# Attention slots of a two-layer kernel reordered, with one exponential and one row maximum over two PSUM banks

### What is the reference?

```python
q, k, v = (proj(wq), proj(wk), proj(wv))          # (B, 32, T, 16), float32
q, k = _apply_rope(q, sin, cos), _apply_rope(k, sin, cos)
scores = jnp.einsum('bnth,bnsh->bnts', q, k) * (1.0 / math.sqrt(h))
scores = jnp.where(jnp.tril(jnp.ones((T, T), dtype=bool)), scores, -jnp.inf)
attn = jax.nn.softmax(scores, axis=-1)
out = jnp.einsum('bnts,bnsh->bnth', attn, v)
out = jnp.einsum('btc,dc->btd', out.transpose(0, 2, 1, 3).reshape(B, T, C), wo)
```

### What was edited?

A slot's TensorE order becomes first pass, its mask, scores, their mask. One exponential and one reduction cover both banks, so the semaphores `ex_d` and `mx_d` count half as far. `PT` has 16 places in place of 15. ScalarE's other work stands behind the exponential of a slot, and the vector engine's `weigh` behind the first reduction of a unit.

```diff
-        PT = sb("PT", [P, 15, L])
+        PT = sb("PT", [P, 16, L])
...
             def maxima(w, slot):
-                pe.wait_ge(mx_d, n)
+                pe.wait_ge(mx_d, n // 2)
...
             def scores(v, slot):
-                pe.wait_ge(ex_d, n)
+                pe.wait_ge(ex_d, n // 2)
...
             for v in range(NU):
                 for s in range(BK // 2):
-                    scores(v, s)
                     if v + 2 < NU:
                         maxima(v + 2, s)
+                        mask_maxima(s)
+                    scores(v, s)
                     mask_scores(s)
-                    if v + 2 < NU:
-                        mask_maxima(s)
...
         @block.scalar
-            def weigh(v, s):
-                n = BK * v + s
-                act.wait_ge(s2, n + 1)
-                if s % 5 == 0 and n >= 15:
+            def weigh(v, slot):
+                n = BK * v + 2 * slot
+                act.wait_ge(s2, n + 2)
+                if n >= 16:
                     act.wait_ge(pv, (n - 15) // BK + 1)
-                act.activation(PT[:, n % 15, :], p2[:, n % 2, :], ACT.Exp, scale=HD ** -0.5).then_inc(ex_d, 1)
+                act.activation(PT[:, n % 16:n % 16 + 2, :], p2[:], ACT.Exp, scale=HD ** -0.5).then_inc(ex_d, 1)
...
-                for s in range(BK):
+                for s in range(BK // 2):
                     weigh(v, s)
-                    if s == 5 and v + 1 < NU:
+                    if s == 2 and v + 1 < NU:
                         keep_rows(v + 1)
-                    if s == 6 and v:
+                    if s == 3 and v:
                         copy_values(v - 1)
-                    if s == 8 and v in split_in:
+                    if s == 4 and v in split_in:
                         for n in split_in[v]:
                             split_high(n)
...
         @block.vector
-            def reduce(w, s):
-                n = BK * w + s
-                dve.wait_ge(s1, n + 1)
+            def reduce(w, kind):
+                dve.wait_ge(s1, BK * w + 2 * kind + 2)
...
                 if kind == 4:
-                    dst, src = mx[:, w % 2, 1, o, :], src.rearrange("p (a c) -> p a c", c=2 * P)
+                    dst, src = mx[:, w % 2, 1], p1[:].rearrange("p o (a c) -> p o a c", c=2 * P)
                 elif kind % 2:
-                    dst, src = blk[:, w % 2, o, kind // 2, :], src.rearrange("p (a c) -> p a c", c=P)
+                    dst, src = blk[:, w % 2, :, kind // 2, :], p1[:].rearrange("p o (a c) -> p o a c", c=P)
                 else:
-                    dst = mx[:, w % 2, TH - 1, o, kind // 2:kind // 2 + 1]
+                    dst, src = mx[:, w % 2, TH - 1, :, kind // 2], p1[:]
                 dve.tensor_reduce(dst, src, AX.X, ALU.max).then_inc(mx_d, 1)
...
             for v in range(NU):
-                if v < NU - 1 and v + 1 not in weigh_late:
-                    weigh(v + 1)
-                for s in range(BK):
+                for s in range(BK // 2):
                     if v + 2 < NU:
                         reduce(v + 2, s)
-                    if s == 5 and v + 2 in weigh_late:
+                    if s == 0 and v < NU - 1 and v + 1 not in weigh_late:
+                        weigh(v + 1)
+                    if s == 2 and v + 2 in weigh_late:
                         weigh(v + 2)
-                    if v % 2 and v >= 3 and s in (3, 5, 7, 9):
-                        invert((v - 3) // 2, (s - 3) // 2)
+                    if v % 2 and v >= 3 and s:
+                        invert((v - 3) // 2, s - 1)
```

More of the change, by code:

```diff
@@ L2459, in values @@
                 if j == 0:
-                    pe.wait_ge(ex_d, BK * (v + 1))
+                    pe.wait_ge(ex_d, BK // 2 * (v + 1))
                     pe.wait_ge(oT_d, v)
@@ L2464, in values @@
                     last = pe.matmul(po[32 * c:32 * c + 32, j * P:L], V1[:, v // UB * TH + j, v % UB * HU + c, :],
-                                     PT[:, (BK * v + s) % 15, at:at + L - j * P],
+                                     PT[:, (BK * v + s) % 16, at:at + L - j * P],
                                      start=(j == 0), stop=(j == TH - 1), skip_group_check=True)
@@ L2504, in output @@
                     if k == 0:
-                        pe.wait_ge(mx_d, BK * NU)
+                        pe.wait_ge(mx_d, BK // 2 * NU)
                         pe.wait_ge(hg_d, N)
@@ L2517, in up @@
                 elif i < 3:
-                    pe.wait_ge(ex_d, BK * NU)
+                    pe.wait_ge(ex_d, BK // 2 * NU)
                 elif i == 3:
@@ L2628, in _ @@
             for v in range(NU):
-                for s in range(BK):
+                for s in range(BK // 2):
                     weigh(v, s)
-                    if s == 2 and v % 2 == 0 and 4 <= v < OUT0 + 1:
+                    if s == 1 and v % 2 == 0 and 4 <= v < OUT0 + 1:
                         high((v - 4) // 2)
-                    if s == 2 and v == OUT0 + 2:
+                    if s == 1 and v == OUT0 + 2:
                         high(KD)
-                    if s == 2 and v == OUT0 + 3:
+                    if s == 1 and v == OUT0 + 3:
                         high(KD + 1)
-                    if s == 5 and v + 1 < NU:
+                    if s == 2 and v + 1 < NU:
                         keep_rows(v + 1)
-                    if s == 6 and v:
+                    if s == 3 and v:
                         copy_values(v - 1)
-                    if s == 8 and v in split_in:
+                    if s == 4 and v in split_in:
                         for n in split_in[v]:
                             split_high(n)
[L2644 to L2648, removed]
+                    if v >= NU - 2 and s < 4:
+                        high_h(0, 4 * (v - NU + 2) + s)
+                    if v in (OUT0, OUT0 + 1) and s >= 3:
+                        copy_output(2 * (v - OUT0) + s - 3)
             copy_values(NU - 1)
@@ L2736, in _ @@
         def _(dve):
-            def reduce(w, s):
-                n = BK * w + s
-                dve.wait_ge(s1, n + 1)
-                if s == 0 and w >= 2:
+            def reduce(w, kind):
+                dve.wait_ge(s1, BK * w + 2 * kind + 2)
+                if kind == 0 and w >= 2:
                     dve.wait_ge(part_d, 4 * (w - 1))
-                src = p1[:, n % 2, :]
-                o, kind = s % 2, s // 2
                 if kind == 4:
-                    dst, src = mx[:, w % 2, 1, o, :], src.rearrange("p (a c) -> p a c", c=2 * P)
+                    dst, src = mx[:, w % 2, 1], p1[:].rearrange("p o (a c) -> p o a c", c=2 * P)
                 elif kind % 2:
-                    dst, src = blk[:, w % 2, o, kind // 2, :], src.rearrange("p (a c) -> p a c", c=P)
+                    dst, src = blk[:, w % 2, :, kind // 2, :], p1[:].rearrange("p o (a c) -> p o a c", c=P)
                 else:
-                    dst = mx[:, w % 2, TH - 1, o, kind // 2:kind // 2 + 1]
+                    dst, src = mx[:, w % 2, TH - 1, :, kind // 2], p1[:]
                 dve.tensor_reduce(dst, src, AX.X, ALU.max).then_inc(mx_d, 1)
             def combine(w):
-                dve.wait_ge(mx_d, BK * (w + 1))
+                dve.wait_ge(mx_d, BK // 2 * (w + 1))
                 dve.tensor_reduce(mx[:, w % 2, 2], blk[:, w % 2, :, :, 1:4], AX.X, ALU.max).then_inc(cm_d, 1)
```

### Where does the old version spend its time?

One profiled execution on the slowest core, in us unless ns is written; L12 is line 12 of the kernel. 1 busy time (PEld: TensorE's weight loads), 2 busy tenths in 40 slices (PEclk: granted clock), 3 DMA queues, 4 the chain that ended last, 5 costly groups with the idle time before them and its releaser, 6 DMA issues. The chain is left out here.

```text
span 1523.4 us, 25175 instructions
## 1 busy us (share of the span) xinstructions
PE 1422.3 (93%) x8344; PEld 1071.1 (70%) x8344; DVE 1146.7 (75%) x1570; ACT 614.4 (40%) x1082; POOL 743.4 (49%) x666
## 2 busy tenths in 40 slices
PE   4799999999999999999999988999989989988998
PEld 3578877877887788788778766777756645445557
DVE  4798897898888988988988876455767666666652
ACT  4344434433443433444434322454442224555551
POOL 3166667567666766666685572322746100222240
PEclk8899999999999999999999998999989989999999
DMA  5234232333333323333323116798455544564222
GB/s 188 84 98 120 90 130 92 97 104 107 86 116 117 103 78 115 111 109 96 117 90 102 65 42 227 271 411 304 138 182 196 170 134 128 155 156 138 80 89 84
DMA packets 89844, 202.79 MB, mean 133 GB/s; under 512 B 13752, under 2 KB 15416, under 8 KB 89512
## 3 DMA queue, kind: packets, MB, share of 16 engines
q1 hardware_dynamic: 86008, 189.50, 39.0%
q0 software_dynamic: 3760, 12.32, 2.5%
HBM read 169.29 MB, written 36.19 MB: 135 GB/s over the span
## 5 line engine op out<-in xcount | busy, mean ns | idle before, releaser
L929 DVE SCALAR_TENSOR_TENSOR ss_cv<-ss_pp,ss_cpar,ss_cv 128x511 f32<-128x511 f32 (+2 forms) x288 | 214.5, 747 | 28.1 <-ACT ss_cv L779 20.7
L949 DVE TENSOR_TENSOR_SCAN ss_Lm<-ss_daz,ss_id 128x1024 f32<-128x1024 f32 x64 | 196.7, 3074 | 0.4
L72 PE MATMUL ss_pp<-xT,wx 128*128 128x512 f32 x384 | 160.0, 417 | 13.2 <-PEq L61 8.9
L73 PE MATMUL ss_pp<-xT,wx 128*128 128x512 f32 x384 | 151.5, 395 | 0.0
L74 PE MATMUL ss_pp<-xT,wx 128*128 128x512 f32 x384 | 151.0, 393 | 0.0
L2584 ACT ACTIVATE fi_PT<-fi_p 128x512 f32<-128x512 f32 x160 | 89.9, 596 | 108.0 <-PE fi_p L2402 108.0
L1097 POOL TENSOR_TENSOR ss_CD<-ss_din,ss_Cc 128x1024 f32<-128x1024 f32 x48 | 119.9, 2499 | 21.6 <-ACT ss_Cc L799 21.6
L1124 POOL TENSOR_TENSOR ss_rstd<-ss_var,ss_half 128x1 f32<-128x1 f32 x64 | 67.4, 1053 | 117.6 <-DVE ss_var L1008 117.1
L1111 POOL TENSOR_TENSOR ss_z<-ss_zf,ss_z 128x512 fp32r<-128x512 f32 x64 | 102.5, 1601 | 28.4 <-ACT ss_z L845 28.3
L72 PE MATMUL ss_pt<-ss_wo,ss_z 128*128 128x512 f32 x256 | 107.7, 421 | 2.3 <-POOL ss_z L1111 2.3
L779 ACT ACTIVATE ss_cv<-ss_pp,ss_cpar 128x512 f32<-128x512 f32 x96 | 74.0, 771 | 87.1 <-PE ss_pp L74 87.1
(11 more groups left out here) (387 smaller groups left out, 3586.5 us busy)
## 6 DMA issues: line engine op xcount, KB each, us to landing
ss_daz<-daz_dram SPq DMA_DIRECT2D x64, 512.0 KB, 3.8
ss_stage<-w_pieces SPq DMA_DIRECT2D x102, 256.0 KB
ss_din<-din_dram SPq DMA_DIRECT2D x48, 512.0 KB, 5.4
mo_raw_gu<-w_gu SPq DMA_DIRECT2D x34, 512.0 KB, 5.6
mo_raw_dn<-w_dn SPq DMA_DIRECT2D x35, 256.0 KB, 7.4
y_dram<-x SPq DMA_DIRECT2D x31, 256.0 KB, 6.5
QK<-q_stack SPq DMA_DIRECT2D x32, 192.0 KB, 4.3
QK<-k_stack SPq DMA_DIRECT2D x32, 192.0 KB, 5.7
```

The source lines that it names most:

```text
L72: pe.matmul(out, lhs[0], rhs[0], start=start, stop=False)
L73: pe.matmul(out, lhs[0], rhs[1], start=False, stop=False)
L929: dve.scalar_tensor_tensor(cv[:, m % 2, i:], pp[:, m % 2, :L - i], cpar[:, m, KC - 1 - i:KC - i], cv[:, m % 2, i:], ALU.mult, ALU.add).the ...
L949: dve.tensor_tensor_scan(Lm[:, j % 2, :], daz[:, j % 2, :], id8[:].rearrange("p h t -> p (h t)"), 0.0, ALU.mult, ALU.add).then_inc(scan, 1)
```

### What were the times without the change?

| | |
|---|---|
| time, median of 3 runs | 1528.06 us (1521.36 to 1530.63) |
| profiled execution, its own time | 1525.58 us |
| its span | 1523.4 us |
| TensorE matmuls busy, whole span | 1422.3 us (93%) |
| vector engine busy | 1146.7 us (75%) |
| ScalarE busy | 614.4 us (40%) |
| attention slots: first maxima, first scores, last scores | 1217.5, 1241.2, 1463.7 us |

### What did the forecast say?

The prediction took a loop between TensorE and ScalarE to bound the attention slots: 21.7 us of exponential waits removed, less 5 for reductions and 2 for packed rows, about 15 us gained, giving 1513 us (1503 to 1527).

### What happened to the run time?

Slower: a run takes 0.68% more time than it did.

| | before | after |
|---|---|---|
| time, median of 4 runs | 1527.10 us (1521.36 to 1530.63) | 1539.47 us (1530.74 to 1555.21) |
| ratio, 95% interval | | 1.0068 (1.0045 to 1.0092) |
| profiled execution, its own time | 1525.58 us | 1530.74 us |
| its span | 1523.4 us | 1529.0 us |
| mean granted clock of TensorE in it | 0.975 | 0.974 |

The change made the kernel slower, by 0.7% or about 10 us. The highest run, 1555.2 us at a granted clock of 0.954, was a slow one and is not in the ratio. The profiled execution is the fastest of the changed kernel's runs, so the two traces differ by only 5.6 us of span; two other runs took 1536.8 us at a clock of 0.969 and 1542.1 us at 0.965.

What follows compares the result with a forecast made beforehand.

Steps and rivals of the forecast that it cites:

- TensorE's own 1.97 us then hides it: Attention slots: the TensorE-ScalarE loop shrinks to 1.9 to 2.1 us, so TensorE's own 1.97 us of work covers it.
- The removed wait: Attention slots: most of the 21.7 us that TensorE's matmuls idle until the exponentials end should go.
- Waits for the reductions: Attention slots: maxima, now ahead of scores, wait for one reduction of both banks; 0.07 us in each of 70 slots, 5 us.
- The packed rows: Vector engine: reciprocals' waits for their packed rows, 12.7 us in all before, come under more pressure in shorter units; 2 us.
- The prediction's stated way to a slower kernel: Attention slots: vector-engine holds (reciprocals, packed-row waits) now stop scores too, costing 25 to 30 us against 21.7; 1534 us.

### Why was the prediction wrong?

The prediction said faster, 1513 us, and the kernel became slower, 1539.5 us in the median.

**The cause of the outcome.** The new order makes TensorE's own work longer by as much as the removed waits had cost. It interleaves two kinds of matmul. Scores and first pass run as pairs on the two 64-row halves of the array (48 or 51 rows each), masks on all 128 rows. Before, a slot ran both kinds of score matmuls and then four masks together. After, it ran first pass, two masks, scores, two masks. With no idle time in either, the same twelve matmuls took 1.44 us in place of 1.15, and in the slots with eight such matmuls 1.30 us in place of 1.00. That is 0.29 us in each slot that has a first pass, and 14 of the 16 units have one in all their five slots: 70 slots, or 20 us. The new order alone, with the old reads, took 1538.2 us (ratio 1.0075, 1.0052 to 1.0099). The whole change with only its masks put side by side again took 1528.1 us (1.0002, 0.9986 to 1.0019). That the cost is in the alternation and not in adding to a bank just written is shown by a run with both masks together and the scores' mask directly behind the scores: 1.15 us again.

The masks are bfloat16 and all the rest float32, so the type alternates as well. The traces tell the two apart for the way back to 64 rows. From the last mask to the second full-height float32 matmul behind it (L72, L73) pass 0.34 us, no more than the usual steps of 0.11 and 0.23 us, so the change of type alone costs nothing. From the last mask to the second pair of 64-row matmuls of 128 columns pass 0.37 us, where the usual steps are 0.11 and 0.06; from a full-height float32 matmul to that second pair 0.49 us, where they are 0.23 and 0.06. So going back to 64 rows costs 0.20 us, with the type changed or not. The other 0.10 us, for the way out of 64 rows, always comes with the change to bfloat16 here, and no run separates them.

The Trainium skill, in TensorEngine Tiling (Array Packing), section Key Properties, says "Changing tiling mode (not just tile) drains the TensorE". The traces agree with it: each of the two groups of score matmuls takes 0.10 us more when it stands alone between full-height work, and the four masks take 0.10 us more in two groups (0.32 and 0.15 against 0.36 us).

The 20 us alone bring the kernel back to where it was, or 2 us above. In the profiled execution the score slots took 229.6 us against 222.3, and the rest of these 7.3 us stands mostly where the granted clock was at or near 0.50: the first unit took 17.0 us against 13.0, and the unit with index 11 took 1.6 us more than in the kernel with the new order alone.

**"TensorE's own 1.97 us then hides it": the step that failed.** The prediction held that TensorE's own work in a slot stays 1.97 us and becomes the bound once the wait for exponentials is gone. The 1.97 us were read from a slot in the old order and carried into the new one. In the changed kernel this work takes about 0.3 us more: in a slot of that shape, 1.34 us in place of 1.03 from the first score matmul to the other work. The sum had a term for removed idle time and two for new waits, and none for the length of TensorE's own stream.

**The removed wait: right in size.** The prediction had most of the 21.7 us that TensorE waited for exponentials go; 3.6 us were left, so 18 of them went. The new order does most of this without any merged read: alone it left 8.2 us. The exponential over both banks was estimated at 1.0 us and took 1.02. But the 20 us of stream filled the hole: over units 1 to 9 the kernel took 121.9 us against 122.7, and in unit 12, where TensorE had had no waits to remove, it lost 1.46 us.

**Waits for the reductions, priced at 5 us: too high for the changed kernel, where they were 1.9 us.** That they were so low is no merit of the order. TensorE itself had become the slower side. With the masks side by side, the stream short again and the reduction starting late, that wait was 18.7 us.

**The packed rows, priced at 2 us: about right.** Every second unit's reciprocals wait for rows that a DMA brings. The third slot of units 3, 5, 7 and 9 was 0.4 to 0.7 us longer than in even units, 2.2 us together. With the reciprocals one slot later this was gone, and the kernel was still 0.6% slower (1.0060, 1.0042 to 1.0077). The prediction's stated way to a slower kernel, 1534 us by vector-engine holds that stop the scores, came near the time by luck: that is not what happened.

**Not in the prediction: the clock at the opening.** TensorE's first unit of scores ran mostly at 0.50, 1.2 GHz, in the profiled execution and took 17.0 us against 13.0. Both kernels have stretches at 0.50 in the opening, after TensorE has waited for reductions between first-pass slots; where they fall differs from run to run. In the one trace of each, the first unit took 17.0 to 19.1 us in the three kernels with the new order, and 13.0 to 15.8 us in the five with the masks together. Of the kernels that were run several times, the one with its masks side by side had a median clock of 0.972 like the kernel before (0.972 and 0.973); the changed one and the other four had 0.969 or 0.970. That the changes themselves lower it is possible and not shown; no run here changed the opening alone.

**Why the merged reads alone bring nothing measurable.** In TensorE's old order they took 1528.8 us (1.0014, 0.9996 to 1.0032), though the score slots were 3.3 us shorter in the trace. That trace is of the fastest run. Part went to the packed rows: with later reciprocals it was 1524.1 us (0.9987, 0.9976 to 0.9997). The rest may lie with the clock, whose medians were 0.969 and 0.970 against 0.972 and 0.973 for the kernel before: a difference of 0.003 can cost up to 4.6 us, an estimate. How much goes to each is open, since the intervals of the ratios are about as wide as these effects.

### What carries over to other kernels?

When an order of TensorE's instructions is changed, count the changes between half-height and full-height matmuls in the old and in the new order, and price them from a stretch where TensorE never waits. A wait removed by reordering must be set against the longer stream, which shows as busy time and in no list of waits. Test an order and a merging apart before adding up their gains.

### What did the runs show of the hardware?

- Alternation of half-height and full-height matmuls costs TensorE 0.29 us per extra return trip in these slots (1.44 against 1.15 us for twelve matmuls): 0.10 us on the way out of 64 rows and 0.20 us on the way back. It is the same in the three kernels with the new order (18.98 to 18.99 us for the unit without waits) and absent in the five without it (17.50 to 17.52 us).
- A change from bfloat16 to float32 between full-height matmuls costs nothing: 0.34 us from the last mask to the second float32 matmul, which is 0.11 and 0.23.
- One read over two PSUM banks saves little against two: 1.02 us against 2 x 0.60 on ScalarE, 1.22 us against 2 x 0.68 on the vector engine.
- In the changed kernel the granted clock was 0.50 from 1240 to 1250 us, though TensorE was busy for 4.89 and 5.00 of each 5 us; it had been idle for 1.41 and 0.67 us between slots just before. Runs of this one kernel differed by 11 us, the longer one at the lower clock (1530.7 us at 0.974, 1542.1 us at 0.965).
